# A graph network kernel on one Trainium2 core: sixteen groups of dense work placed between the pieces of the preparation, and two chunks of edges in each of the last twenty groups

### Which function is being tuned?

```python
def rgcn_layer(x, src, dst, edge_type, W, root, bias):
    out0 = x @ root + bias
    def body(out, inputs):
        r, Wr = inputs
        mask = (edge_type == r).astype(x.dtype)
        s = segment_sum(x[src] * mask[:, None], dst, N)
        cnt = segment_sum(mask, dst, N)
        h = s / maximum(cnt, 1.0)[:, None]
        return out + einsum('nbi,bio->nbo', h.reshape(N, 64, 4), Wr).reshape(N, 256), None
    return scan(body, out0, (arange(16), W))[0]

h = relu(rgcn_layer(x, src, dst, type, W1, root1, bias1))
y = layernorm(x + rgcn_layer(h, src, dst, type, W2, root2, bias2))
```

### What does the change do?

The dense work needs neither counts nor tables, so sixteen groups are moved ahead of the first phase, and the pieces of the preparation are put one by one into their steps, between the two additions of x on VectorE. The one-hot table moves from GpSimd to VectorE (one sixteenth in each step), the split of the relation weights from VectorE to GpSimd. The copies of the sums move to ScalarE, and a carry is spread by comparing the target with the segment's edge value instead of by a scan. The 180 groups left take 200 chunks: 160 one each, and the last 20 two each. The buffers of x no longer share memory with the preparation's. The loads are reordered and spread over two queues.

```diff
+DENSE = 16
+PAIRED = NCH - (NG + 1 - DENSE)
+SINGLE = NCH - 2 * PAIRED
...
# SyncE
+            for u in range(4):
+                x_load(Idx(u))
+            sp.wait_ge(memsets, 1)
...
+            for k in range(DENSE):
+                step(Idx(k), ())
+                if k == 2:
+                    ends_trip()
+                if k == 3:
+                    second_weights()
+                if k == 4:
+                    carry_trip()
+                if k == 6:
+                    lin_pads()
+                if k == SUM_STEP + 1:
+                    lin_store(0)
+                if k == SUM_STEP + 2:
+                    lin_store(1)
+                    lin_load()
+                if k < DENSE - 1:
+                    type_load(k + 1)
             phase_a(step)(sp)
# GpSimd
+            for k in range(DENSE):
+                low_x(Idx(k + 3), 0)
+                low_x(Idx(k + 3), 1)
+                if k == 0:
+                    split_w(0, 2 * (k + 4))
+                if k == 5:
+                    split_w(1, 2 * (k + 4))
...
+            for k in range(SINGLE + PAIRED):
+                g3 = Idx(DENSE + k + 3)
+                ns = (k,) if k < SINGLE else (2 * k - SINGLE, 2 * k - SINGLE + 1)
...
# ScalarE
+            def step(g, ns, sum_pieces=()):
...
+                if not past(g3):
+                    xt_copy(g3, 1, size(g3))
+                if len(ns) > 1:
+                    carry_rows(ns[1])
+                normalise(g, size(g))
+                if len(ns) > 1:
+                    aggregate_copy(ns[1])
+                for p in sum_pieces[3:6]:
+                    sum_copy(p)
# VectorE
+            def add_carry(k, counts, at):
+                dve.wait_ge(carry_in, 16)
+                link(nc.vector.tensor_scalar(spread, dseg[:, 1:SL + 1], edge_f[:, k:k + 1], carry[:, k:k + 1],
+                                             ALU.is_equal, ALU.mult))
+                link(nc.vector.tensor_tensor(counts[:, :], counts[:, :], spread, ALU.add))
...
+            def step(g, ns):
+                g1 = g.plus(1)
+                more = not past(g1)
+                add_x(g, 0, size(g))
+                if ns:
+                    chunk_messages(ns[0])
+                    sum_messages(ea, ns[0])
+                elif g.at == 0:
+                    mark_runs()
+                elif g.at == 1:
+                    scan_forward()
+                elif g.at == 2:
+                    scan_backward()
+                elif g.at == 4:
+                    scan_carries()
+                elif g.at == 6:
+                    add_carry(0, fwd, 0)
+                elif g.at == 7:
+                    add_carry(1, bwd, 1)
+                elif g.at == 8:
+                    join_counts()
+                elif g.at == TABLE_STEP:
+                    tables()
+                add_x(g, 1, size(g))
                 if more:
+                    low_h(g1, 0, size(g1))
+                statistics(g, 0, size(g))
                 if more:
+                    low_h(g1, 1, size(g1))
+                if len(ns) > 1:
+                    suffix_matrix(ea, ns[1])
+                    chunk_messages(ns[1])
+                    sum_messages(ea, ns[1])
+                statistics(g, 1, size(g))
+                before_moments(g)
+                moments(g, size(g))
+                if not ns:
+                    mark_types(g.at)
+                elif not past_chunks(ns[-1].plus(1)):
+                    suffix_matrix(ea, ns[-1].plus(1))
+                scales(g, size(g))
# TensorE
+            def step(g, ns, sum_pieces=()):
+                g1, g3 = g.plus(1), g.plus(3)
                 if not past(g1):
                     layer1(g1, 0, size(g1))
+                layer2(g, 1, size(g))
                 if not past(g1):
                     layer1(g1, 1, size(g1))
+                if ns:
+                    if not past_chunks(ns[0].plus(1)):
+                        slot_weights(ea, 0, ns[0].plus(1))
+                    aggregate(ns[0])
+                for p in sum_pieces[0:3]:
+                    sum_rows(p)
                 if not past(g3):
                     transpose_x(g3, 0, size(g3))
                     transpose_x(g3, 1, size(g3))
                 if not past(g1):
                     layer2(g1, 0, size(g1))
+                if len(ns) > 1:
+                    if not past_chunks(ns[1].plus(1)):
+                        slot_weights(ea, 0, ns[1].plus(1))
+                    aggregate(ns[1])
+                for p in sum_pieces[3:6]:
+                    sum_rows(p)
```

More of the change, by code:

```diff
@@ L54 @@
 PIECES = -(-SL // 512)
[L55 to L58, removed]
+TROW = SLOTS // DENSE
+SUM_BANKS = (1, 5, 6)
+SUM_STEP, TURN_STEP, TABLE_STEP = 9, 13, 14
+assert P_PRO + 8 * P_IT == NCH and A_PRO + 4 * A_IT == SINGLE and DENSE + SINGLE + PAIRED == NG + 1
+assert TROW * DENSE == SLOTS
 A_LEAD = 3
@@ L62 @@
 AX = mybir.AxisListType
+WORK = 9 * EP + 4 * SL
 class Idx:
@@ L164, in program @@
         sd_e, rs_e, nb_e = (sb(s, [P, 2]) for s in ("sd_e", "rs_e", "nb_e"))
-        work = sb("work", [P, 7 * (SL + 2)])
+        work = sb("work", [P, WORK])
         def carver():
@@ L186, in program @@
         carve = carver()
[L187 to L196, removed]
-        carve = carver()
-        xg = carve(4, 4 * D).rearrange("p b (j d) -> p b j d", j=4)
-        zg = carve(2, 4, D)
-        xt = carve(2, G)
+        dseg, tseg, bwd = carve(SL + 2).bitcast(I32), carve(SL).bitcast(I32), carve(SL)
+        fwd = tseg.bitcast(F32)
+        half = (SL + 2) // 2
+        oh, same = carve(half).bitcast(BF16)[:, 0:SL], carve(half)
+        spread = work[:, 3 * SL + 2 + half:4 * SL + 2 + half]
+        same = same.bitcast(BF16)[:, 0:SL + 1]
+        sums = (fwd[0:SEG, :], bwd[0:SEG, :])
+        carve = carver()
+        e_cols = carve(3 * EP).bitcast(I32).rearrange("p (k c) -> p k c", k=3)
+        rank_int = carve(EP).bitcast(I32)
+        e_dst, e_at, e_rel, part, rank = (carve(EP) for _ in range(5))
+        d_row, along_row, before, less = carve(SL).bitcast(I32), carve(SL), carve(SL), carve(SL)
+        carve = carver()
         xe = carve(4, D)
@@ L298, in _ @@
[L298 to L334, removed]
@@ L355, in x_load, with type_load @@
                 sp.dma_start(xg[0:m, g.at % 4], group(x, g.n) if m == P else tail(x)).then_inc(x_in[g.at % 4], 16)
[L357 to L362, removed]
+            def type_load(k):
+                if k:
+                    sp.wait_ge(onehot_ready, k)
+                sp.dma_start(trow[:, :], typ_slots.rearrange("c (o p) -> o (c p)", o=1)[
+                    0:1, k * TROW:(k + 1) * TROW].broadcast_to([96, TROW])).then_inc(ld_trow, 16)
+            def step(g, ns):
+                before, g4 = g.plus(-1), g.plus(4)
+                for n in ns:
+                    if n.at > 0:
+                        agg_store(n.plus(-1))
+                    src_store(n)
+                if g.at > 0:
                     y_store(before, size(before))
@@ new lines, in carry_trip, with second_weights @@
+            def carry_trip():
+                sp.wait_ge(carry_ready, 1)
+                sp.dma_start(seg_carry.rearrange("(s r) q -> r s q", r=R), carry_r[:, :, :]).then_inc(carry_out, 16)
+                sp.wait_ge(carry_out, 16)
+                sp.dma_start(carry[:, :], seg_carry).then_inc(carry_in, 16)
+            def second_weights():
+                sp.wait_ge(w_ready, 1)
+                for k in range(3):
+                    sp.dma_start(wf[32 * k:32 * k + 16, :], w2).then_inc(ld_w, 16)
@@ new lines, in lin_pads, with lin_store, lin_load @@
+            def lin_pads():
+                for t in range(2):
+                    lin = (lin_len, lin_count)[t]
+                    sp.dma_start(lin[E:LIN].rearrange("(o k) -> o k", o=1), pad_one).then_inc(lin_out, 16)
+            def lin_store(t):
+                sp.wait_ge(rows_copied, PIECES * (t + 1))
+                lin = (lin_len, lin_count)[t]
+                sp.dma_start(lin[0:E].rearrange("(s k) -> s k", s=SEG), sums[t]).then_inc(lin_out, 16)
+            def lin_load():
+                sp.wait_ge(lin_out, 64)
+                sp.wait_ge(ltile_set, 1)
+                for t in range(2):
+                    lin = (lin_len, lin_count)[t]
+                    for h, (c0, m) in enumerate(((0, P), (P, NCH - P))):
+                        sp.dma_start(ltile[0:m, 2 * t + h, 2:P],
+                                     lin[EC * c0:EC * (c0 + m)].rearrange("(c k) -> c k", k=EC)).then_inc(ltile_in, 16)
+                        if t == 0:
+                            sp.dma_start(ltile[0:m, h, 0:1],
+                                         lin[EC * (c0 + 1):EC * (c0 + 1 + m)].rearrange("(c k) -> c k", k=EC)[:, 0:1],
+                                         allow_slow_non_contiguous=True).then_inc(ltile_in, 16)
@@ L444, in sort_edges, with low_x, w_link, split_w @@
                 pool.wait_ge(reloaded, 16 * (2 * SEG + 3 * NCH))
+            def low_x(g, k, m=P):
```

(141 more changed lines are left out.)

342 lines of the change are left out of this document (116 added, 226 removed).

### What did one profiled run look like?

How to read it: one execution, slowest core, us unless ns; L and a number is a source line. 1 busy time by engine, 2 the same in 40 slices (tenths; PEclk the granted TensorE clock), 3 DMA queues, 4 the chain that set the end, 5 groups by cost and what they waited for, 6 DMA issues and landing times.

```text
span 2779.9 us, 54664 instructions
## 1 busy us (share of the span) xinstructions
PE 2541.3 (91%) x14642; PEld 2100.9 (76%) x14642; DVE 2488.2 (90%) x5422; ACT 1635.6 (59%) x3558; POOL 1832.5 (66%) x1630
## 2 busy tenths in 40 slices
PE   0259999999999999999999999979999999999997
PEld 0048888888888888888888888857777777777775
DVE  4949999999999989999999999979999999999998
ACT  0037777777777767777777777734444444444443
POOL 2866666666666666666666666656666666666664
PEclk9979999999999999999999999989999999999999
DMA  5335555555555664444444444444444444444442
GB/s 89 99 123 171 170 178 171 167 178 171 169 176 175 167 160 173 172 177 171 169 177 173 167 176 176 160 128 146 136 139 136 136 135 135 134 132 129 125 115 60
DMA packets 231130, 419.77 MB, mean 151 GB/s; under 512 B 48596, under 2 KB 153172, under 8 KB 230716
## 3 DMA queue, kind: packets, MB, share of 16 engines
q1 hardware_dynamic: 176300, 315.35, 34.5%
q0 software_dynamic: 51200, 94.10, 13.5%
q10 hardware_dynamic: 3584, 9.83, 1.2%
HBM read 248.41 MB, written 181.85 MB: 155 GB/s over the span
## 4 chain that ended last, share of the span: by engine, by line
PE 59%; issue 20%; DVE 12%; DMA 4%; POOL 3%; DVEq 1%; ACT 1%; SPq 0%; POOLq 0%; ACTq 0%
PE psum L1032 19%; PE psum L1017 19%; PE psum L1003 6%; PE psum L1026 3%; PE psum L1014 3%; PE psum L1043 3%; PE psum L1054 3%; DVE st_e L969 3%; POOL onehot L454 2%; DMA trow<-typ_slots 2%; DVE work L879 2%; DMA out_y<-work 1%; DVE work L898 1%; DVE work L962 1%; DVE mv_e L978 1%
## 5 line engine op out<-in xcount | busy, mean ns | idle before, releaser
L482 POOL TENSOR_TENSOR xt_lo<-work,xt_hi 128x512 fp32r<-128x512 f32 x392 | 521.4, 1345 | 382.8 <-ACT xt_hi L570 382.8
L892 DVE SCALAR_TENSOR_TENSOR work<-work,psum 128x1024 f32<-128x1024 f32 x400 | 485.3, 1213 | 10.9 <-issue 10.8
L898 DVE TENSOR_REDUCE work<-work 128x256 f32<-128x1024 f32 x400 | 486.4, 1216 | 7.0
L1032 PE MATMUL psum<-root_hi,ht_lo 128*128 128x256 f32 x1568 | 442.3, 282 | 0.0
L1032 PE MATMUL psum<-root_lo,ht_hi 128*128 128x256 f32 x1568 | 441.5, 282 | 0.0
L1032 PE MATMUL psum<-root_hi,ht_hi 128*128 128x256 f32 x1568 | 439.7, 280 | 0.0
L580 ACT ACTIVATE work<-work,nb_d,rs_d 128x256 f32<-128x256 f32 (+1 forms) x784 | 407.6, 591 | 32.2 <-DVE nb_d L871 32.0
L558 ACT ACTIVATE ht_hi<-psum 128x512 fp32r<-128x512 f32 x392 | 233.9, 597 | 308.3 <-PE psum L1017 154.3
L1136 PE MATMUL psum<-root_sb,work 128*128 128x256 f32 x1600 | 380.4, 381 | 0.8 <-ACT work L650 0.8
L831 DVE SCALAR_TENSOR_TENSOR ht_lo<-psum,ht_hi 128x512 fp32r<-128x512 f32 x392 | 268.8, 686 | 85.6 <-ACT ht_hi L558 85.5
L469 POOL DMA_INDIRECT work<-agg,slot_ix x200 | 204.3, 1021 | 194.6 <-DVE work L943 185.9
(11 more groups left out here) (123 smaller groups left out, 5488.5 us busy)
## 6 DMA issues: line engine op xcount, KB each, us to landing
work<-in_x SPq DMA_DIRECT2D x195, 512.0 KB, 4.9
out_y<-work SPq DMA_DIRECT2D x195, 512.0 KB, 3.6
src_rows<-work SPq DMA_DIRECT2D x200, 128.0 KB, 3.0
agg<-work SPq DMA_DIRECT2D x200, 128.0 KB, 3.2
work<-src_rows SPq DMA_DIRECT2D x200, 128.0 KB, 2.1
work<-agg SPq DMA_DIRECT2D x200, 128.0 KB, 2.0
trow<-typ_slots ACTq DMA_DIRECT2D x31, 240.0 KB, 2.9
work<-in_x,src_sb POOLq DMA_INDIRECT x200, 3.1
```

The source lines that it names most:

```text
L482: nc.gpsimd.tensor_tensor(xt_lo[:, b, k, 0:4 * m], xt[:, k, 0:4 * m], xt_hi[:, b, k, 0:4 * m].bitcast(F32), ALU.subtract).then_inc(xt_spli ...
L892: nc.vector.scalar_tensor_tensor(out_ap, four, scalar, w_ap, op, ALU.mult).then_inc(e.prod, 1)
L898: nc.vector.tensor_reduce(msg[:, b, :].rearrange("p (b o) -> p o b", o=4), prod[:, b, :].rearrange("p (o b i) -> p o b i", o=4, i=4), AX.X ...
L1032: last = nc.tensor.matmul(psum[0:m, ZB, a * D:(a + 1) * D], part[:, j, t * m:(t + 1) * m], root[:, j, :], start=False, stop=(a == 1 and j ...
```

### What were the times without the change?

| what | value |
|---|---|
| time, median of 3 | 2791.34 us (2788.49 to 2797.29) |
| profiled execution: its time / its span | 2781.68 us / 2779.9 us |
| TensorE, VectorE, ScalarE, GpSimd busy | 2541.3, 2488.2, 1635.6, 1832.5 us |
| VectorE's two checks on the segment rows (L726, L727) | 36.34 to 43.20 us |
| GpSimd's last piece of the one-hot table (L454) | begins at 162.22 us, takes 1.83 |
| VectorE's last product of the first phase (L892) | begins at 1832.42 us |
| VectorE's first addition of the second phase (L943) | begins at 1851.48 us |

### What did the forecast say?

Bounds: preparation until 181.28 us, then 8.38 us a group with TensorE busy 748.86 and VectorE 699.70 of 750. 131 - 41 - 51 = 39 us gained from 2791.3: 2752 us, between 2715 and 2785 8 times in 10.

### Did it help?

Run time went up by 2.3%.

The changed kernel takes 2857.96 us (2856.84 to 2860.0) where the kernel before takes 2791.94. The two medians stand as 1.0236 to 1; the ratio on record is 1.0226, with a 95% interval of 1.0208 to 1.0244. The profiled execution has a span of 2856.9 us; TensorE is busy 2596.6 us, VectorE 2507.2, ScalarE 1633.6, GpSimd 1776.0.

A forecast was written before the change was run, and what follows sets the result against it.

The forecast's parts named there:

- the chunk-only steps that vanish: End of the first phase: four steps with a chunk and no group disappear, credited 11 us against the paired steps' 62.
- 131 us are gained: Start: first second-layer matmul at 50 us instead of 181.28, as dense groups no longer wait for the preparation.
- the loop: Main loop's one-chunk groups: no term in the sum; a group took 8.38 us before the change.
- 11.5 a step: Last twenty groups, second chunk each: VectorE's 7.8 us become 10.5, with waits 11.5; 51 us given back net.
- the way to the other side: Pieces stall TensorE, clock halves, paired chunks run serially: 14 us a paired step, dense stage 15 more, about 2817 us.
- a plain one should take 7.6 us: Sixteen dense groups: no chunk frees about 0.9 us of TensorE a step; all sixteen 175 us, 41 given back.
- The weight split on GpSimd: Sixteen dense groups: GpSimd's split may hold them 5 us more, taking them from 170 to 175 us.

### Why was the prediction wrong?

The kernel was forecast at 2752 us, faster, and took 2858, slower by 2.3%. **The main cause:** the change starts the dense work 133.6 us earlier and gives back 214 us afterwards: 102 in the last twenty groups, 57 in the main loop, 55 in the sixteen dense groups. The sum had 51, nothing and 41 for them (the 51 after crediting the chunk-only steps that vanish; counted so, 96 were measured). Two accidents of order make the difference between gain and loss. With one copy on ScalarE moved ahead of the deviation and a copy of x in the paired steps (the last twenty, with one group and two chunks each) the changed kernel took 2793.9 us; with VectorE's suffix matrix (a 128x128 table, made once a chunk, that sums the chunk's edges) also moved away from GpSimd's subtraction it took 2752.9, 1.2% less than the kernel before.

- *Right: "131 us are gained" at the start.* The first second-layer matmul came at 47.7 us (forecast 50) instead of 181.3, and the first addition of x 133.6 us earlier.
- *Put at nothing: the loop.* The sum took the 160 groups with one chunk for unchanged. They cost 56.7 us more; one step in each of the loop's 38 passes (four groups each) takes 9.7 us instead of 8.4. There the suffix matrix begins 0.02 to 0.04 us ahead of GpSimd's subtraction for the low part of x, instead of 0.04 to 0.05, loses the race and takes 1.47 us instead of 0.32. The same race made in the kernel before, by one idle register instruction and one wait, made it 64 us slower (2850.4). Moved away from the subtraction, the suffix matrices take 0.34 us throughout, the loop loses its long steps and 40 of the 56.7 us; 5 more are the first step with a chunk, which takes 13.6 us. What moved the start is argued and not shown: the groups run sixteen ahead of the chunks, so a wait of VectorE in the first step of a pass no longer shares its register with another, and a register instruction of 0.04 us (40 ns in all 38 records) stands in front of the suffix matrix. No run took it away. The Trainium skill, page "SBUF — State Buffer", section "Who interferes with whom", says that VectorE with two inputs from SBUF and a reading GpSimd instruction contend for one port, and that the one that issues first blocks the other wholly. On the block the trace agrees: the suffix matrix (inputs: one table, and one column spread to the table's size) ends 0.15 us behind GpSimd's first subtraction. On who issues first the recorded starts don't decide: matrices recorded up to 0.037 us ahead of the subtraction lose. Not foreseeable from the busy times, but the profile before had the sign: the 128x4 scale of the norm took 0.84 us in each step.
- *Mis-sized: "11.5 a step" for the last twenty groups.* It took 13.8, and the stretch cost 96 us net, where 51 were forecast. VectorE's work was priced well (10.5 us forecast; with the copy moved a step took 10.2 us with VectorE busy 94 us of 100). The waits were not: ScalarE copies the second chunk's carry rows (two rows of the chunk before, which its aggregate adds on) only after the deviation and a copy of x, TensorE waits 2.9 us for it with the next group's first layer queued behind, VectorE then waits for TensorE, and TensorE's granted clock falls to 0.86. The prediction named this chain as the way to the other side, at 14 us a step, and gave all slower outcomes a chance of 0.06, though the diff shows the order of all three queues. Moving the copy gave 64 us, more than the 45 missed, with the clock back at 1.00. Giving the last forty chunks a step each instead gave 56 us.
- *Mis-sized: "a plain one should take 7.6 us" for the dense groups (those without a chunk).* Plain steps took 9.4 to 11.0, the sixteen 189.7 instead of 175. The 7.6 came from TensorE's busy time alone. A dense step of 9.4 us has TensorE busy 7.97 and VectorE 7.29, and TensorE waits 0.88 us for an addition of x and 0.60 for a low part of h. Leaving out the messages (product and sum, 2.4 us) freed little on VectorE: in their place it waits 2.1 us for the second layer. The slice of the one-hot table (1.02 us and more) was added between moments and scales, ahead of the next addition of x. Behind it stands the scale of the norm, and GpSimd's second subtraction blocks it here too: 1.18 us instead of 0.16. The fifteenth dense step, whose scale took 0.16, was the shortest with 8.7 us, though it holds the tables as well. All this is argued from the trace; no run moved the slice or the scale. The weight split on GpSimd, priced at 5 us, shows in the third step, of 17.4 us where 13.6 were forecast: ScalarE waits 8.2 us for GpSimd there.

That the kernel with both moves took 2752.9 us and the forecast was 2752 is luck: its dense groups are as slow as the changed kernel's (189.7 us against 175 forecast), and its paired steps quicker than forecast (10.2 us against 11.5).

### What carries over to other kernels?

Price a step by its chain, not by the busiest engine: work taken off an engine where it would otherwise wait frees little, and a piece put on the chain can cost its full length (here argued from the dense steps, not tried). When one step gets a second round of a chain that crosses engines, write down the order in each engine's queue: what stands ahead of the hand-over sets the step. And if an instruction's longest time is several times its median at unchanged size, look at what GpSimd starts at that moment: a start moved by some hundredths of a microsecond can cost over a microsecond every time.

### What did the runs show of the hardware that was not expected?

- A blocked VectorE instruction shows as a long one, not as a wait: 1.47 us for a 128x128 suffix matrix that takes 0.32, and 0.83 for a 128x4 scale that takes 0.16 in the paired steps, where GpSimd subtracts at another time. A shift of about 0.08 us decided between 2786 and 2850 us. Over the eight kernels every suffix matrix recorded up to 0.037 us ahead of the subtraction was blocked, and none recorded 0.043 us or more ahead.
- It works the other way too. GpSimd's cast of 16x1024 takes 1.03 us in the quickest records and 7.29 when VectorE runs a scan with two inputs. It ends 0.8 us behind the scan, in the dense groups of the kernel after, timelines of VectorE and of GpSimd:

```profile
62.32 7.46 DVE L898 TENSOR_TENSOR_SCAN work<-work 128x3125 f32<-128x3125 bf16 x1
```

```profile
63.32 7.29 POOL L510 CAST wcat<-wf 16x1024 bf16<-16x1024 f32 x1
```

- Moving a loop of VectorE by 36 or 226 instructions neither made nor removed a stall. But these two kernels, with the memsets and a small extra tile, were 28 and 9 us quicker than the same kernels without; the cause stays open.
